# A sigmoid autoencoder on one core: two sets of PSUM banks for the last logits, and all of w issued from ScalarE's queue

## The chip, the cores and the metric

The kernel runs on one core of one Trainium2 chip. The metric is the device time of one execution in microseconds (us). Beside it stands one execution taken with the hardware profiler; its rows give the work of every engine, of the DMA queues and of the 16 DMA engines that serve the core.

## The reference

```python
# r_x: (1024, 10202) float32, sparse, ones scaled by 8;  w: (10202, 32);  b: (32,)
h = jax.nn.sigmoid(x @ w + b)        # (1024, 32)
y_pred = jax.nn.sigmoid(h @ w.T)     # (1024, 10202)
```

x is read once (41.8 MB), y is written once (41.8 MB) and w is 1.3 MB, all in float32.

## The kernel before, in words

The 1024 rows are eight tiles of 128 rows, and the 10202 columns of a tile are five chunks of up to 2048 columns (the fifth has 2010). One chunk is one load of x and one store of y, of 1 MB each. A chunk is four rounds, and a round is four blocks of 128 columns.

For each chunk TensorE turns its 16 blocks into the three `turn_ps` banks (`turn`, L312), VectorE copies every round from PSUM into `turned` (`copy_round`, L241), TensorE multiplies with w and sums in `sum_ps` (`add`, L320), and one chunk of logits of the tile before is computed into the four banks of `logit_ps` (`decode`, L338: four matmuls of 512 columns). ScalarE takes the sigmoid of these four banks in two activations of 128x1024 into `y_sb` (`probs`, L181), and issues the stores from its own queue (`store`, L170). The store of a chunk is issued just behind the first activation of the next one. After the fifth chunk of a tile `copy_quarters`, `add_quarters` (L327) and `hidden` (L195) make h out of the sums.

In the steady part the logits of a tile are computed two chunks late (`LATE = 2`), beside the turning of the next tiles. Behind the last turning seven chunks of logits are left: chunks 3 and 4 of tile 6 (counted from 0) and all five of tile 7. There is one set of logit banks, so `decode` waits until both activations of the chunk before have read it:

```python
                if not first:
                    pe.wait_ge(probs_ready, EVACS * (CHUNKS * t + c))
```

SyncE issues the loads: first four DMAs of w (`w_loads`, 256 KB each, each into 32 partitions, rows of 4 KB), then the ten loads of x of the first two tiles, and then one load as each chunk has been turned. x_sb holds ten chunks and y_sb ten more. The raw w lies in the last slots of y_sb until VectorE has transposed it: `w_rows` (L260) makes the rows that `add` needs, and the first of them stands ahead of the first `copy_round` on VectorE; `w_columns` (L266) makes those of `decode`. ScalarE's queue issues four DMAs of the bias, and after `w_padded` seven small ones of the end of w (`w_end_loads`, 60 KB and less), which the third `w_rows` needs.

Of the kernel before, what the change touches and what calls it, by code (L numbers as in the profile page):

```python
# [5 lines left out]
def rec_autoencoder(nc: bass.Bass, x: bass.AP, w: bass.AP, b: bass.AP, y: bass.AP):  # L6
# [12 lines left out]
    D = w.shape[1]  # L19
    P = 128  # L20
    G = P // D
    TILES = ROWS // P
# [3 lines left out]
    ROUNDS = BLOCKS // ROUND  # L26
# [3 lines left out]
    CHUNKS = ROUNDS // CHUNK_ROUNDS  # L30
    BANK = 512
    TURN_BANKS = 3
# [4 lines left out]
    EVACS = 2  # L37
    LATE = 2
# [6 lines left out]
    def chunk_cols(c):  # L45
        return slice(c * CHUNK, min(V, (c + 1) * CHUNK))

    ctx = ExitStack()
    with ctx:
        def sb(name, shape, dt=f32):  # L50
            return ctx.enter_context(nc.sbuf_tensor(name, shape, dt))

        def pb(name, shape):
            return ctx.enter_context(nc.psum_tensor(name, shape, f32))

        def sem(name):
            return ctx.enter_context(nc.semaphore(name))
# [7 lines left out]
        h_sb = sb("h_sb", [P, 2, P])  # L65
        bias = sb("bias", [P, 1])
# [6 lines left out]
        w_raw = y_sb[:, 2 * CHUNKS - 2:, :].rearrange("p a b -> p (a b)")[:, 0:PARTS * D * D].rearrange(  # L73
            "p (m j d) -> p m j d", j=D, d=D)

        turn_ps = [pb(f"turn_ps{i}", [P, BANK]) for i in range(TURN_BANKS)]
        sum_ps = pb("sum_ps", [P, BANK])
        logit_ps = pb("logit_ps", [P, G * BANK])

        w_padded = sem("w_padded")  # L80
        w_loaded = sem("w_loaded")
# [3 lines left out]
        bias_loaded = sem("bias_loaded")  # L85
# [5 lines left out]
        round_copied = sem("round_copied")  # L91
# [3 lines left out]
        h_ready = sem("h_ready")  # L95
        logits_ready = sem("logits_ready")
        probs_ready = sem("probs_ready")
# [5 lines left out]
        w_loads = [(w_raw[g * D:(g + 1) * D, 0:PARTS - 1, :, :].rearrange("p m j d -> p m (j d)"),  # L103
                    w[0:full, :].rearrange("(m i g j) d -> g i m (j d)", m=PARTS - 1, i=D, g=G)[g])
                   for g in range(G)]
# [3 lines left out]
        for g in range(G):  # L109
            n = min(D, V - end - g * D)  # L110
            if n > 0:
                at = g * D + end_blocks
# [5 lines left out]
        @block.sync  # L118
        def _(sp):
            def load(t, parity, c):  # L120
                cols = chunk_cols(c)
                slot = parity * CHUNKS + c
                sp.dma_start(x_sb[:, slot, 0:cols.stop - cols.start],
                             x_tiles[t, :, cols]).then_inc(x_loaded[slot], 16)

            def tile_step(t, parity):
                for c in range(CHUNKS):
                    sp.wait_ge(round_turned, ROUNDS * t + (c + 1) * CHUNK_ROUNDS)
                    load(t + 2, parity, c)

            for to, rows in w_loads:
                sp.dma_start(to, rows).then_inc(w_loaded, 16)  # L132
            for t in range(2):
                for c in range(CHUNKS):
                    load(t, t, c)
            with sp.Fori(0, (TILES - 2) // 2) as i:
                for e in range(2):
                    tile_step(2 * i + e, e)
            for slot in range(2 * CHUNKS):
                sp.wait_ge(stored[slot], 16 * TILES // 2)  # L140
# [23 lines left out]
        @block.scalar  # L164
        def _(act):
            def store(t, parity, c):
                cols = chunk_cols(c)
                slot = parity * CHUNKS + c
                act.wait_ge(probs_ready, EVACS * (CHUNKS * t + c + 1))
                act.dma_start(y_tiles[t, :, cols],  # L170
                              y_sb[:, slot, 0:cols.stop - cols.start]).then_inc(stored[slot], 16)

            def probs(t, parity, c, uses):
                slot = parity * CHUNKS + c
                if uses is not None:
                    act.wait_ge(stored[slot], 16 * uses)
                act.wait_ge(logits_ready, CHUNKS * t + c + 1)  # L177
                cols = y_sb[:, slot, :].rearrange("p (k g j) -> p g k j", g=G, j=D)
                for e in range(EVACS):
                    per = G // EVACS  # L180
                    nc.scalar.activation(  # L181
                        cols[:, e * per:(e + 1) * per, :, :],
                        logit_ps[:, e * per * BANK:(e + 1) * per * BANK].rearrange(
                            "p (g k j) -> p g k j", g=per, j=D),
                        ACT.Sigmoid).then_inc(probs_ready, 1)
                    if e == 0 and (uses is not None or c or parity):

                        if c:
                            store(t, parity, c - 1)
                        else:  # L190
                            store(t - 1, 1 - parity, CHUNKS - 1)

            def hidden(t, parity):
                act.wait_ge(sum_ready, t + 1)
                nc.scalar.activation(h_sb[:, parity, :], sum_ps[:, P:2 * P], ACT.Sigmoid,  # L195
                                     bias=bias[:, 0:1]).then_inc(h_ready, 1)

            def tile_step(t, parity, late_uses, uses):
                for c in range(CHUNKS):
                    if c == 1:  # L200
                        hidden(t - 1, 1 - parity)
                    if c < LATE:
                        probs(t - 2, parity, CHUNKS - LATE + c, late_uses)
                    else:
                        probs(t - 1, 1 - parity, c - LATE, uses)

            for g in range(G):
                act.dma_start(bias[g * D:(g + 1) * D, 0:1], b.rearrange("(d o) -> d o", o=1)).then_inc(bias_loaded, 16)
            act.wait_ge(w_padded, 1)
            for to, rows in w_end_loads:  # L210
                act.dma_start(to, rows).then_inc(w_end_loaded, 16)
            act.wait_ge(consts_ready, 1)
            nc.scalar.activation(warm[0:1, 0:1], ident[0:1, 0:1], ACT.Sigmoid)  # L213
            act.wait_ge(bias_loaded, 16 * G)
            hidden(0, 0)
            for c in range(CHUNKS - LATE):
                probs(0, 0, c, None)
            tile_step(2, 0, None, None)
            tile_step(3, 1, None, 1)
            with act.Fori(0, (TILES - 4) // 2) as i:  # L220
                tile_step(2 * i + 4, 0, i + 1, i + 1)
                tile_step(2 * i + 5, 1, i + 1, i + 2)
            last = (TILES - 1) % 2
            probs(TILES - 2, 1 - last, CHUNKS - LATE, TILES // 2 - 1)
            hidden(TILES - 1, last)
            for c in range(CHUNKS - LATE + 1, CHUNKS):
                probs(TILES - 2, 1 - last, c, TILES // 2 - 1)
            for c in range(CHUNKS):
                probs(TILES - 1, last, c, TILES // 2 - 1)
            store(TILES - 1, last, CHUNKS - 1)  # L230

        @block.vector
# [64 lines left out]
        def _(pe):  # L297
# [27 lines left out]
            def add_quarters(t):  # L325
                pe.wait_ge(quarters_copied, t + 1)
                nc.tensor.matmul(sum_ps[:, P:2 * P], same_d[:, :], quarters[:, :],  # L327
                                 start=True, stop=True).then_inc(sum_ready, 1)

            def decode(t, parity, c, first):  # L330
                if c == 0:
                    pe.wait_ge(h_ready, t + 1)
                if not first:
                    pe.wait_ge(probs_ready, EVACS * (CHUNKS * t + c))
                for g in range(G):
                    at = slice(g * D, (g + 1) * D)
                    cols = w_cols[at, c * CHUNK_BLOCKS:(c + 1) * CHUNK_BLOCKS, :].rearrange("d k j -> d (k j)")
                    ins = nc.tensor.matmul(logit_ps[:, g * BANK:(g + 1) * BANK], h_sb[at, parity, :], cols,  # L338
                                           start=True, stop=True)
                ins.then_inc(logits_ready, 1)  # L340

# [26 lines left out]
            for c in range(CHUNKS):  # L368
                chunk_step(1, 1, 1, c, False)
                if c >= LATE:  # L370
                    pe.wait_ge(w_cols_ready, 1 + (c - LATE) * CHUNK_BLOCKS // PART_BLOCKS)
                    decode(0, 0, c - LATE, c == LATE)
            pe.wait_ge(w_cols_ready, PARTS)
            with pe.Fori(0, (TILES - 2) // 2) as i:
                for e in range(2):
                    t = 2 * i + 2 + e
# [3 lines left out]
                            decode(t - 1, 1 - e, c - LATE, False)  # L380
            last = (TILES - 1) % 2
            add(TILES - 1, last, CHUNKS - 1)
            decode(TILES - 2, 1 - last, CHUNKS - LATE, False)
            add_quarters(TILES - 1)
            decode(TILES - 2, 1 - last, CHUNKS - LATE + 1, False)
            for c in range(CHUNKS):
                decode(TILES - 1, last, c, False)


# [21 lines left out]
```

## Time and profile before

| | |
|---|---|
| device time, median of 3 runs | 215.66 us (215.18 to 215.93) |
| the profiled execution's own time | 215.16 us |
| its span, first to last instruction | 213.3 us |
| TensorE, VectorE, ScalarE busy | 175.3, 113.2, 81.9 us |
| moved by DMA | 85.06 MB, a mean of 399 GB/s over the span |

The profiled execution lies 1.86 us above its span and 0.5 us under the median of the runs. An engine's busy time is a sum over stages with different limits: the kernel has a start (loads only, to about 13 us), a steady part (to about 180 us) and a tail (logits and stores only), and each has to be read by itself. The DMA share is the mean busy share of the 16 DMA engines, so that one busy engine out of 16 shows as 0.06.

### The profile page before, as it was taken

The page shows a single profiled execution, that of the slowest core. Times are in us where ns is not written, and L with a number is a line of the kernel's source. Part 1 is how long each engine was busy: PE and PEld are TensorE (multiplying, and loading weights), DVE is VectorE, ACT ScalarE, POOL GpSimd, SP SyncE. Part 2 cuts the span into 40 slices and gives each one's busy share as a digit, 9 for nine tenths or more (in the row PEclk, how much of TensorE's full clock was granted, in tenths as well). Part 3 has the DMA queues.
Part 4 walks back from the last instruction along what each step waited for, and adds up shares of the span by engine and source line. Part 5 has one row for each costly group of instructions (what it writes and reads, how often), then busy time and mean ns, then how long its engine had stood idle before and what let it go on. Part 6 is the DMA issues. An engine that isn't in the chain of part 4 may idle for free.

```text
span 213.3 us, 5610 instructions
## 1 busy us (share of the span) xinstructions
PE 175.3 (82%) x2256; PEld 118.3 (55%) x2256; DVE 113.2 (53%) x182; ACT 81.9 (38%) x90; POOL 3.0 (1%) x12
## 2 busy tenths in 40 slices
PE   0059877899999999999999999999999998356430
PEld 0057666657676776676676677767766764010000
DVE  0339899966764675467556746664665562000000
ACT  0200000035543553454355435444545453743450
POOL 5000000000000000000000000000000000000000
PEclk9999999999999999999999999999999999755555
DMA  6999999999999999999999999999999999999567
GB/s 149 274 365 424 421 419 420 424 414 422 426 425 424 420 424 427 419 425 419 432 422 430 422 425 429 422 433 419 433 422 430 420 415 416 418 416 383 227 287 308
DMA packets 12170, 85.06 MB, mean 399 GB/s; under 512 B 1599, under 2 KB 1599, under 8 KB 3966
## 3 DMA queue, kind: packets, MB, share of 16 engines
q1 hardware_dynamic: 6080, 42.84, 49.7%
q10 hardware_dynamic: 6078, 42.05, 47.5%
q8 instruction: 9, 0.15, 0.3%
q14 instruction: 3, 0.02, 0.0%
HBM read 43.09 MB, written 41.79 MB: 398 GB/s over the span
## 4 chain that ended last, share of the span: by engine, by line
PE 75%; issue 6%; ACT 5%; DMA 5%; DVE 5%; SPq 1%; ACTq 0%; DVEq 0%
PE turn_ps L312 34%; PE logit_ps L338 23%; PE sum_ps L320 17%; ACT y_sb L181 5%; DMA x_sb<-in_r_x_dram 5%; DVE turned L241 4%; SPq L132 1%; DVE w_sb L260 1%; PE sum_ps L327 1%; DVE w_cols L266 0%; ACTq L170 0%; DVE turned L245 0%; DVEq L239 0%; ACTq L177 0%; ACTq L220 0%
## 5 line engine op out<-in xcount | busy, mean ns | idle before, releaser
L241 DVE COPY turned<-turn_ps 128x512 f32<-128x512 f32 x152 | 94.6, 683 | 54.9 <-PE turn_ps L312 54.8
L181 ACT ACTIVATE y_sb<-logit_ps 128x1024 f32<-128x1024 f32 x80 | 77.6, 1022 | 87.4 <-PE logit_ps L338 87.4
L312 PE MATMUL turn_ps<-ident,x_sb 128*128 128x128 f32 (+1 forms) x640 | 86.8, 283 | 16.8 <-DMA x_sb<-in_r_x_dram 13.0
L312 PEld LDWEIGHTS turn_ps<-ident,x_sb 128*128 128x128 f32 (+1 forms) x640 | 70.0, 143 | 46.4 <-issue 35.1
L338 PE MATMUL logit_ps<-w_cols,h_sb 32*128 32x512 f32 x320 | 50.9, 708 | 13.4 <-ACT y_sb L181 13.4
L320 PE MATMUL sum_ps<-turned,w_sb 128*32 128x128 f32 (+1 forms) x1280 | 43.3, 276 | 0.5 <-ACT h_sb L195 0.5
L320 PEld LDWEIGHTS sum_ps<-turned,w_sb 128*32 128x32 f32 (+1 forms) x1280 | 32.5, 109 | 11.5 <-ACT h_sb L195 5.3
L338 PEld LDWEIGHTS logit_ps<-w_cols,h_sb 32*128 32x128 f32 x320 | 13.5, 198 | 27.5 <-ACT y_sb L181 18.0
L195 ACT ACTIVATE h_sb<-sum_ps,bias 128x128 f32<-128x128 f32 x8 | 2.9, 368 | 32.8 <-PE sum_ps L327 32.8
L260 DVE STREAM_TRANSPOSE w_sb<-y_sb 128x1024 f32<-128x1024 f32 x3 | 6.1, 2048 | 9.0 <-DMA y_sb<-in_L_rec_w_dram 9.0
L266 DVE STREAM_TRANSPOSE w_cols<-y_sb 128x1024 f32<-128x1024 f32 x3 | 5.9, 1973 | 0.0
L244 DVE COPY turned<-turn_ps 128x384 f32<-128x384 f32 x8 | 4.4, 550 | 0.0
L213 ACT ACT_TABLE_LOAD x1 | 1.3, 1283 | 5.9 <-issue 5.9
L251 DVE COPY quarters<-sum_ps 128x128 f32<-128x128 f32 x8 | 2.3, 292 | 2.3 <-PE sum_ps L320 2.0
L327 PE MATMUL sum_ps<-quarters,same_d 128*128 128x128 f32 x16 | 3.2, 281 | 0.0
L327 PEld LDWEIGHTS sum_ps<-quarters,same_d 128*128 128x128 f32 x16 | 2.4, 191 | 0.8 <-issue 0.8
L245 DVE COPY turned<-turn_ps 90x128 f32<-90x128 f32 x8 | 2.2, 278 | 0.0
L158 POOL TENSOR_SCALAR_AFFINE_SELECT same_d<-same_d 128x128 f32<-128x128 f32 x4 | 1.2, 308 | 0.6
L151 POOL MEMSET y_sb<- 128x1024 f32 x1 | 1.0, 951 | 0.3 <-POOLq L400 0.3
L153 POOL TENSOR_SCALAR_AFFINE_SELECT ident<-ident 128x128 f32<-128x128 f32 x1 | 0.3, 292 | 0.2 <-POOL ident L152 0.2
L213 ACT ACTIVATE warm<-ident 1x1 f32<-1x1 f32 x1 | 0.2, 202 | 0.0
L155 POOL MEMSET same_d<- 128x128 f32 x1 | 0.2, 204 | 0.1
(5 smaller groups left out, 0.6 us busy)
## 6 DMA issues: line engine op xcount, KB each, us to landing
x_sb<-in_r_x_dram SPq DMA_DIRECT2D x32, 1024.0 KB, 21.8
out_dram<-y_sb ACTq DMA_DIRECT2D x32, 1024.0 KB, 17.4
x_sb<-in_r_x_dram SPq DMA_DIRECT2D x8, 1005.0 KB, 24.1
out_dram<-y_sb ACTq DMA_DIRECT2D x8, 1005.0 KB, 17.2
y_sb<-in_L_rec_w_dram SPq DMA_DIRECT2D x4, 256.0 KB, 5.0
y_sb<-in_L_rec_w_dram ACTq DMA_DIRECT2D x4, 60.0 KB
bias<-in_L_rec_b_dram ACTq DMA_DIRECT2D x4, 0.1 KB, 4.7
y_sb<-in_L_rec_w_dram ACTq DMA_DIRECT2D x2, 4.0 KB
```

What stands on the lines that cost most here:

```text
L181: nc.scalar.activation(cols[:, e * per:(e + 1) * per, :, :], logit_ps[:, e * per * BANK:(e + 1) * per * BANK].rearrange("p (g k j) -> p g ...
L195: nc.scalar.activation(h_sb[:, parity, :], sum_ps[:, P:2 * P], ACT.Sigmoid, bias=bias[:, 0:1]).then_inc(h_ready, 1)
L241: nc.vector.tensor_copy(turned[:, slot, :], bank[:, :]).then_inc(round_copied, 1)
L244: nc.vector.tensor_copy(turned[:, slot, 0:whole], bank[:, 0:whole])
L245: nc.vector.tensor_copy(turned[0:LAST, slot, whole:], bank[0:LAST, whole:]).then_inc(round_copied, 1)
L251: nc.vector.tensor_copy(quarters[:, :], sum_ps[:, 0:P]).then_inc(quarters_copied, 1)
L260: nc.vector.transpose(w_sb[:, blocks, :].rearrange("p i d -> p d i"), w_raw[:, m, :, :].rearrange("p j d -> p d j")).then_inc(w_rows_ready, 1)
L266: nc.vector.transpose(w_cols[:, blocks, :].rearrange("p i j -> p j i"), w_raw[:, m, :, :]).then_inc(w_cols_ready, 1)
L312: ins = nc.tensor.transpose(bank[0:n, j * P:(j + 1) * P], x_sb[:, slot, at:at + n], ident[:, :])
L320: ins = nc.tensor.matmul(sum_ps[j * D:(j + 1) * D, 0:P], w_sb[0:n, ROUND * r + j, :], turned[0:n, (parity * ROUNDS + r) % TURNED, j * P:(j ...
L327: nc.tensor.matmul(sum_ps[:, P:2 * P], same_d[:, :], quarters[:, :], start=True, stop=True).then_inc(sum_ready, 1)
L338: ins = nc.tensor.matmul(logit_ps[:, g * BANK:(g + 1) * BANK], h_sb[at, parity, :], cols, start=True, stop=True)
```

## The change

Two things are changed.

First, the tail. The three turning banks and the sum's bank become slices of one four-bank tensor `work_ps`. Chunk 4 of tile 6 and chunks 1 and 3 of tile 7 have their logits in `work_ps`, the others in `logit_ps`, and `decode` waits for the activations of the chunk before the one before (`behind = 1`). Ahead of the first use of `work_ps` TensorE waits until the last round is copied and until `hidden` has read the sums of the last tile. On ScalarE `hidden` of the last tile now stands ahead of chunk 3 of tile 6, not behind it.

Second, the start. The four DMAs of w go from SyncE's queue to the head of ScalarE's queue, the small ones of the end of w stand behind them, and those of the bias behind these. The first DMA of SyncE's queue is now the first load of x.

```diff
-        turn_ps = [pb(f"turn_ps{i}", [P, BANK]) for i in range(TURN_BANKS)]
-        sum_ps = pb("sum_ps", [P, BANK])
+        work_ps = pb("work_ps", [P, (TURN_BANKS + 1) * BANK])
+        turn_ps = [work_ps[:, i * BANK:(i + 1) * BANK] for i in range(TURN_BANKS)]
+        sum_ps = work_ps[:, TURN_BANKS * BANK:]
         logit_ps = pb("logit_ps", [P, G * BANK])
...
-            for to, rows in w_loads:
-                sp.dma_start(to, rows).then_inc(w_loaded, 16)
...
-            for g in range(G):
-                act.dma_start(bias[g * D:(g + 1) * D, 0:1], b.rearrange("(d o) -> d o", o=1)).then_inc(bias_loaded, 16)
+            for to, rows in w_loads:
+                act.dma_start(to, rows).then_inc(w_loaded, 16)
             act.wait_ge(w_padded, 1)
             for to, rows in w_end_loads:
                 act.dma_start(to, rows).then_inc(w_end_loaded, 16)
+            for g in range(G):
+                act.dma_start(bias[g * D:(g + 1) * D, 0:1], b.rearrange("(d o) -> d o", o=1)).then_inc(bias_loaded, 16)
...
-            probs(TILES - 2, 1 - last, CHUNKS - LATE, TILES // 2 - 1)
             hidden(TILES - 1, last)
-            for c in range(CHUNKS - LATE + 1, CHUNKS):
-                probs(TILES - 2, 1 - last, c, TILES // 2 - 1)
+            probs(TILES - 2, 1 - last, CHUNKS - 2, TILES // 2 - 1)
+            probs(TILES - 2, 1 - last, CHUNKS - 1, TILES // 2 - 1, work_ps)
             for c in range(CHUNKS):
-                probs(TILES - 1, last, c, TILES // 2 - 1)
+                probs(TILES - 1, last, c, TILES // 2 - 1, work_ps if c % 2 else logit_ps)
...
-                    pe.wait_ge(probs_ready, EVACS * (CHUNKS * t + c))
+                    pe.wait_ge(probs_ready, EVACS * (CHUNKS * t + c - behind))
...
-            decode(TILES - 2, 1 - last, CHUNKS - LATE, False)
+            decode(TILES - 2, 1 - last, CHUNKS - 2, False)
             add_quarters(TILES - 1)
-            decode(TILES - 2, 1 - last, CHUNKS - LATE + 1, False)
+            pe.wait_ge(round_copied, ROUNDS * TILES)
+            pe.wait_ge(h_ready, TILES)
+            decode(TILES - 2, 1 - last, CHUNKS - 1, True, work_ps)
             for c in range(CHUNKS):
-                decode(TILES - 1, last, c, False)
+                decode(TILES - 1, last, c, False, work_ps if c % 2 else logit_ps, 1)
```

## Rows read from the trace of the kernel before

**Rows 1.** The page: busy DMA engines and their rate in 40 slices
```profile
DMA  6999999999999999999999999999999999999567
GB/s 149 274 365 424 421 419 420 424 414 422 426 425 424 420 424 427 419 425 419 432 422 430 422 425 429 422 433 419 433 422 430 420 415 416 418 416 383 227 287 308
```

**Rows 2.** Instructions of the tail in order: start, us, engine, line, operation, idle before
```profile
180.01 1.14 PE L338 MATMUL logit_ps<-w_cols,h_sb 32*128 32x512 f32 x8 [1.04 <-ACT y_sb L181]
181.08 0.49 PE L327 MATMUL sum_ps<-quarters,same_d 128*128 128x128 f32 x2
...
183.10 0.37 ACT L195 ACTIVATE h_sb<-sum_ps,bias 128x128 f32<-128x128 f32 x1
...
199.72 2.09 PE L338 MATMUL logit_ps<-w_cols,h_sb 32*128 32x512 f32 x8 [2.12 <-ACT y_sb L181]
201.94 1.02 ACT L181 ACTIVATE y_sb<-logit_ps 128x1024 f32<-128x1024 f32 x1 [2.27 <-PE logit_ps L338]
201.97 0.34 ACTq L170 DMA_DIRECT2D out_dram<-y_sb  x1
...
202.86 1.02 ACT L181 ACTIVATE y_sb<-logit_ps 128x1024 f32<-128x1024 f32 x1
...
206.17 0.34 ACTq L170 DMA_DIRECT2D out_dram<-y_sb  x1
...
208.12 0.34 ACTq L170 DMA_DIRECT2D out_dram<-y_sb  x1
```

**Rows 3.** Stretches: us, busy PE, PEld, DVE, ACT, POOL, TensorE clock, DMA share, GB/s
```profile
170.00:190.00 20.00, 14.27 (x169) 7.59 (x167) 5.32 (x10) 10.44 (x12) 0.00 (x0) 0.84 1.01 418
180.00:213.30 33.30, 13.66 (x58) 3.53 (x58) 0.00 (x0) 13.82 (x15) 0.00 (x0) 0.56 0.83 343
...
202.00:203.00 1.00, 0.00 (x0) 0.00 (x0) 0.00 (x0) 1.00 (x2) 0.00 (x0) 0.50 0.36 147
...
206.00:207.00 1.00, 0.02 (x3) 0.00 (x0) 0.00 (x0) 0.85 (x1) 0.00 (x0) 0.50 0.06 25
...
212.00:213.00 1.00, 0.00 (x0) 0.00 (x0) 0.00 (x0) 0.00 (x0) 0.00 (x0) 0.50 0.03 8
```

**Rows 4.** Stores issued at 189.34, 201.97, 206.17, 208.12: us to landing
```profile
out_dram<-y_sb ACTq DMA_DIRECT2D x1, 1005.0 KB, 10.9
...
out_dram<-y_sb ACTq DMA_DIRECT2D x1, 1024.0 KB, 5.9
...
out_dram<-y_sb ACTq DMA_DIRECT2D x1, 1024.0 KB, 4.2
out_dram<-y_sb ACTq DMA_DIRECT2D x1, 1005.0 KB, 4.8
```

**Rows 5.** The start in order of time, and the first load of x to landing
```profile
0.75 1.81 SPq L132 DMA_DIRECT2D y_sb<-in_L_rec_w_dram  x4
2.60 43.90 SPq L123 DMA_DIRECT2D x_sb<-in_r_x_dram  x19
8.95 2.00 DVE L260 STREAM_TRANSPOSE w_sb<-y_sb 128x1024 f32<-128x1024 f32 x1 [8.95 <-DMA y_sb<-in_L_rec_w_dram]
13.04 5.66 PE L312 MATMUL turn_ps<-ident,x_sb 128*128 128x128 f32 x32 [13.04 <-DMA x_sb<-in_r_x_dram]
14.17 0.69 DVE L241 COPY turned<-turn_ps 128x512 f32<-128x512 f32 x1 [3.21 <-PE turn_ps L312]
...
x_sb<-in_r_x_dram SPq DMA_DIRECT2D x1, 1024.0 KB, 10.3
```

**Rows 6.** Stretches of the start: columns as in Rows 3
```profile
3.00:4.00 1.00, 0.00 (x0) 0.00 (x0) 0.00 (x0) 0.00 (x0) 0.69 (x3) 1.00 0.95 242
...
7.00:13.00 6.00, 0.00 (x0) 0.00 (x0) 2.00 (x1) 0.38 (x2) 0.00 (x0) 1.00 1.02 299
1.40:15.30 13.90, 2.26 (x11) 2.29 (x12) 2.97 (x3) 1.49 (x2) 2.16 (x8) 1.00 0.97 281
...
13.00:40.00 27.00, 22.91 (x311) 19.38 (x312) 24.55 (x34) 0.37 (x1) 0.00 (x0) 1.00 1.01 420
```

More of the change, by code:

```diff
@@ L171, in store, with probs @@
                               y_sb[:, slot, 0:cols.stop - cols.start]).then_inc(stored[slot], 16)
-            def probs(t, parity, c, uses):
+            def probs(t, parity, c, uses, logits=logit_ps):
                 slot = parity * CHUNKS + c
@@ L182, in probs @@
                         cols[:, e * per:(e + 1) * per, :, :],
-                        logit_ps[:, e * per * BANK:(e + 1) * per * BANK].rearrange(
+                        logits[:, e * per * BANK:(e + 1) * per * BANK].rearrange(
                             "p (g k j) -> p g k j", g=per, j=D),
@@ L328, in add_quarters, with decode @@
                                  start=True, stop=True).then_inc(sum_ready, 1)
-            def decode(t, parity, c, first):
+            def decode(t, parity, c, first, logits=logit_ps, behind=0):
                 if c == 0:
@@ L337, in decode @@
                     cols = w_cols[at, c * CHUNK_BLOCKS:(c + 1) * CHUNK_BLOCKS, :].rearrange("d k j -> d (k j)")
-                    ins = nc.tensor.matmul(logit_ps[:, g * BANK:(g + 1) * BANK], h_sb[at, parity, :], cols,
+                    ins = nc.tensor.matmul(logits[:, g * BANK:(g + 1) * BANK], h_sb[at, parity, :], cols,
                                            start=True, stop=True)
```

## The prediction

> **What bounds the kernel now.** I read four views, in this order. The page's two lines of the DMA engines come first [rows 1]: the 16 engines are at 9 tenths or more from the second slice to the 36th, and at some 420 GB/s from the fourth on. So the middle of the kernel is bound by transfers, although TensorE looks as busy there. Two stretches are not filled: the start, at 149, 274 and 365 GB/s, and the last three slices, at 227 to 308.
>
> The second view is the tail in order of time [rows 2]. In its last part a chunk goes round in 4.20 us: the stores of 201.97 and of 206.17 are one round apart. Of it 2.09 us are the eight matmul passes (199.72 to 201.81), 0.13 us the way to ScalarE, and 1.94 us the two activations (201.94 to 203.88), with 0.04 us back. The engines take turns on one set of banks. This is what the chain of waits ends with, and it invites the reading that the tail is bound by the turns.
>
> The third and fourth views speak against that. The stretches [rows 3] show that in the gaps between stores the DMA share doesn't fall to zero: 0.06 in 206 to 207 us. One engine of 16 is 0.0625. So one DMA engine is still at work while fifteen have run dry. The landings of the stores [rows 4] say the same. Issue time [rows 2] plus time to landing gives, for the stores issued at 201.97, 206.17 and 208.12: 207.87, 210.37 and 212.92. They land 2.50 and 2.55 us apart, although they were issued 4.20 and 1.95 us apart. The store of 189.34 landed at 200.24, and two more lie between it and that of 201.97, so the 7.63 us between their landings are three intervals of 2.54 us. From the first load of x, landed at 2.60 + 10.3 = 12.9 us [rows 5], to the last store there are 39 loads and 40 stores, 79 transfers of 1 MB in 200.0 us: 2.53 us each. The same pace in the tail as over the whole kernel means that one engine, the slowest one, never had a pause. Its mean fellow needs 1.0486 MB / 0.420 = 2.50 us by [rows 6], so over 79 transfers it loses about 2.5 to 3 us, on top of what it had lost in the start.
>
> One check remains: does that engine wait for the store of 206.17? It landed in 4.2 us, the least of all. A transfer with nothing ahead of it costs some 0.7 us to begin (a share of 0.36 in 202 to 203 us is 16 engines busy from about 202.7, behind the issue of 201.97), 2.5 us of data, and about 0.9 us to be reported (the last bytes move just behind 212, where the share is 0.03, and the landing is at 212.92), 4.1 us in all. So at 206.9 the slow engine had just run out of the store before, to within 0.1 us. The turns have used up its backlog exactly at the end, not before.
>
> **The tail, part by part.** With two sets, the order is: logits of tile 6's chunk 3 from 180.01, quarters at 181.08 to 181.57, `hidden` for 0.37 us to about 182.0 [rows 2], and the first activation of chunk 3 at 182.0 where it was 181.28, so 0.7 us late. Then each chunk costs the larger of ScalarE's 1.94 us and TensorE's 2.09 plus a wait of about 0.06, since either works on its own set: 2.15 us if the granted clock falls to 0.50 as before (its lower level, 1.2 GHz; it fell after TensorE began to sit idle between the turns), and 1.94 if it stays at 1.00, where the same matmuls take 1.14 us [rows 2]. Seven chunks end at 182.0 + 7 x 2.15 = 197.1, or at 195.6. The last store is issued at about 197 in place of 208.12: 11 us sooner for the issue. The new waits ahead of the first use of `work_ps` (last round copied, `h_ready`) are met by 182.05; behind them on TensorE stands only the tail's own work.
>
> What is late next is the transfer. All stores now wait in the slow engine's queue, and it has as many of them as before, at 2.53 us each. It ends when it ended: 212.9. I take a gain of 0.0 for the tail; its bounds are a gain of 0.1 (the check above) and the gain if all engines share the work evenly. That one follows from [rows 3]: from 180 us on 343 x 33.3 = 11.42 MB are moved; at the 418 GB/s of the stretch that is filled they take 27.3 us and end at 207.3, landed by 208.2, a gain of 4.7 us. The nearest row is that of the landings, so I stay at its end, 0.0.
>
> The Trainium skill (Perfetto Trace Analysis, Matmuls) asks that independent groups of matmuls rotate through PSUM banks, so that the evacuation of one overlaps the next. By it the tail would gain, and the sum would be that of the volume; the landings show an end that the banks don't set.
>
> **The start, part by part.** The four DMAs of w took SyncE's queue from 0.75 to 2.56 us [rows 5]; now the first load of x is issued at 0.75, 1.85 us sooner, and w beside it. The DMA engines had begun with w at about 1.4 us anyway, so the earlier issue alone gives no more than what they lacked in the first two seconds, some 0.2 us. What counts is how fast both go together. Before, w alone moved at 242 GB/s [rows 6], since x stood behind it, against 420 for x alone. From 7 to 13 us the small loads of w's end ran beside x: 299 GB/s. Now w's 256 rows of 4 KB and the 63 of its end alternate with as many rows of x of 8 KB, if either queue gets every other packet: 1.3 + 2.6 = 3.9 MB until w is in. Before, 3.9 MB were in after 13.9 us, at 281 GB/s. At 299 they take 13.0 us, a gain of 0.9. But w's part is larger now than in the stretch from 7 to 13, so the rate lies nearer to w's own. I take half, a gain of 0.4 us, and bounds of a gain of 3.1 (a rate of 360, halfway from 299 to 420) and a loss of 2.2 us (242, w's rate for all of it: 16.1 us). The slow engine is assumed to gain as the mean does.
>
> On the compute side w lands later: 16 rows of it per DMA engine between as many of x, about 12 to 13.5 us where it was 8.95. `w_rows(0)` stands ahead of the first copy, so that copy starts at 14 to 15.5 against 14.17 [rows 5]. The first chunk of x will be there sooner, so TensorE has three banks turned by then and makes up a part. Up to 1.3 us late, at a cost of nothing: the transfers have ten loads queued at that time, and in the tail the computing is now 11 us ahead of what the stores need. Without that cover it would be 1.3 us. The end of w is needed by the third `w_rows` at 27 us and the bias by the first `hidden` at 38; both have long landed.
>
> **The sum.** 215.16 - 0.0 (tail) - 0.4 (start) = 214.8 for the profiled execution; that one lies 0.5 under the median, so 215.66 - 0.4 = 215.2 to 215.3. I say 215.2.
>
> **The rivals.** (a) The start is mixed well: w, which can't use more than 242 GB/s by itself, leaves room that x fills. For it: the 242. Against: the 299 in the stretch where both ran. Price from 0.65 up to 3.1 us, in the middle 1.6: 214.0. The Trainium skill (SBUF — State Buffer, Door 1: The DMA port swizzle) says that 32 partitions are reached through only half of the 16 ports, about 218 GB/s; the 242 agrees roughly, and by that rule x's rows could use the other half. (b) The tail is bound by the turns after all, or the engines even out: 4.7 us, 211.0. For it: the chain of waits and the DMA shares of the tail. Against: landings evenly spaced by 2.5 us. (c) Slower: x's rows, alternating with w's on each DMA engine, stand behind writes that are confined to 32 partitions, and the slow engine loses more than before. For it: 299 where both ran is well under 420. It decides from a rate under 281 GB/s over the first 3.9 MB; at 255 they take 15.3 us, 1.4 more: 217.1. (d) The moved DMAs change nothing, as the engines are the same ones: 215.6; it goes with my forecast.
>
> **How the numbers follow.** A measurement of this kernel tells 0.3% from no change, 0.65 us. The forecast with (d), within that, gets 0.40; (a) 0.29; (b) 0.11; (c) 0.20. So faster 0.40, same 0.40, slower 0.20. The range takes in all but most of (b) and the far end of (c): 212.6 (the best bound of the start) to 217.0. The likeliest case's own range is 214.9 to 216.2.
>
> **What would show it.** In the changed kernel: the last store is issued near 197 us, but lands more than 13 us later; ScalarE's activations stand 1.94 to 2.15 us apart per chunk; the DMA share is at 1.0 until about 207 and then falls over several us toward 0.06, and doesn't end at once; landings in the tail stay 2.5 us apart. In the start the first matmul comes at 8 to 10 us in place of 13.04, the first copy at 14 to 15.5, and the rate over 1.4 to 15.3 us is near 290. The prediction is wrong if the share falls at once from 1.0 to 0 near 208 (then (b)), or if 3.9 MB are in long before or after 14.8 us ((a) and (c)).

## The result: 1.2% slower, and the profile after

The changed kernel takes 218.14 us (median of 4 runs, 217.88 to 218.37) against 215.56 us before (4 runs beside it): a ratio of 1.012, 95% interval 1.0098 to 1.0141, or 2.6 us more. The profiled execution took 218.37 us, its span is 216.6. The forecast was 215.2 with a range up to 217.0, so both its direction and its range were wrong.

The page of the changed kernel, the lines that answer to [rows 1]:

```profile
DMA  6999999999999999999999999999999999999960
GB/s 191 294 275 300 419 421 422 418 423 414 424 427 418 429 421 426 422 418 425 427 425 426 428 424 428 425 423 428 427 427 420 426 411 419 418 410 421 420 269 21
```

The low rates at the beginning now last four slices, not three, and the end has changed its shape: full to the 38th slice, then nearly nothing at 21 GB/s.

The start of the changed kernel in order of time, as in [rows 5], and the four DMAs of w (issued at 0.75 to 2.4 us; the last number of such a row is the us from issue to landing):

```profile
8.43 2.79 PE L313 MATMUL work_ps<-ident,x_sb 128*128 128x128 f32 x12 [8.43 <-DMA x_sb<-in_r_x_dram]
...
15.97 2.03 DVE L261 STREAM_TRANSPOSE w_sb<-y_sb 128x1024 f32<-128x1024 f32 x1 [15.97 <-DMA y_sb<-in_L_rec_w_dram]
17.86 2.59 DVE L242 COPY turned<-work_ps 128x512 f32<-128x512 f32 x4
...
y_sb<-in_L_rec_w_dram ACTq DMA_DIRECT2D x1, 256.0 KB, 5.4
y_sb<-in_L_rec_w_dram ACTq DMA_DIRECT2D x1, 256.0 KB, 8.3
y_sb<-in_L_rec_w_dram ACTq DMA_DIRECT2D x1, 256.0 KB, 11.2
y_sb<-in_L_rec_w_dram ACTq DMA_DIRECT2D x1, 256.0 KB, 13.8
```

x is there 4.6 us sooner and w 7.0 us later. TensorE turns three banks and then stands idle until the first copy, which comes 3.7 us later than before. The next view is of stretches (columns as in [rows 3]: the last two are the share of busy DMA engines and GB/s); first the changed kernel, then the kernel before.

```profile
7.00:13.00 6.00, 2.79 (x12) 2.42 (x12) 0.00 (x0) 1.49 (x2) 0.00 (x0) 1.00 1.00 274
13.00:20.00 7.00, 1.40 (x7) 1.40 (x8) 4.02 (x5) 0.00 (x0) 0.00 (x0) 1.00 1.02 267
0.00:20.00 20.00, 4.19 (x19) 3.82 (x20) 4.02 (x5) 1.49 (x2) 3.02 (x12) 1.00 0.93 254
```

```profile
13.00:20.00 7.00, 6.96 (x67) 6.30 (x68) 5.37 (x9) 0.00 (x0) 0.00 (x0) 1.00 1.01 416
0.00:20.00 20.00, 6.96 (x67) 6.30 (x68) 7.38 (x10) 1.49 (x2) 3.02 (x12) 1.00 0.91 294
```

From 13 to 20 us the kernel before moves 416 GB/s, the changed one 267, at a share of busy DMA engines just as full. Less what they move from 13 us on (2.91 and 1.87 MB, below), the changed kernel was still ahead at 13 us, with 3.21 MB against 2.97. In 20 us they move 5.88 and 5.08 MB; 0.80 MB are 1.9 us at 420 GB/s, the larger part of the 2.6 us; from 20 us on the two run at about the same rate (418 and 422 GB/s up to 40 us), and where the rest is lost wasn't traced. What else is in the queues in these seven microseconds, the view of the DMA queues tells (queue: packets, MB, share), first of the changed kernel, then of the one before; q1 is SyncE's, q10 ScalarE's:

```profile
q1 hardware_dynamic: 200, 1.51, 80.7%
q10 hardware_dynamic: 193, 0.36, 21.0%
```

```profile
q1 hardware_dynamic: 404, 2.91, 100.8%
q10 hardware_dynamic: 3, 0.00, 0.1%
```

In the changed kernel the last of w, its end and the bias are still on their way, beside x. x gets 1.51 MB for 80.7% of the DMA engines' time, where it had got 2.91 MB for all of it: a megabyte of x took 1.5 times as much of that time.

The tail of the changed kernel, stretches and the last store (issued, then to landing):

```profile
184.04 1.14 PE L340 MATMUL logit_ps<-w_cols,h_sb 32*128 32x512 f32 x8 [1.04 <-ACT y_sb L181]
...
197.65 0.34 ACTq L170 DMA_DIRECT2D out_dram<-y_sb  x1
199.48 0.34 ACTq L170 DMA_DIRECT2D out_dram<-y_sb  x1
...
190.00:200.00 10.00, 4.59 (x36) 1.25 (x32) 0.00 (x0) 9.27 (x10) 0.00 (x0) 1.00 1.01 415
...
211.00:215.00 4.00, 0.00 (x0) 0.00 (x0) 0.00 (x0) 0.00 (x0) 0.00 (x0) 0.50 0.06 24
...
out_dram<-y_sb ACTq DMA_DIRECT2D x1, 1005.0 KB, 16.6
```

The matmuls of the tail begin 4.03 us later than in [rows 2], and yet the last store is issued 8.6 us sooner, at 199.48. It lands 16.6 us later, at 216.1. From 211 to 215 us the share is 0.06: one DMA engine of 16 works alone, at 24 GB/s, and TensorE, VectorE and ScalarE have long finished.

### The profile page after: what moved, and what is told of

Same layout as the page of the kernel before. It is cut to its first block, busy times and chain, and to the rows that moved or that the text cites. A ratio compares the mean times of both kernels' runs of the same rounds, so it can differ in the third digit from the quotient of the medians.

```text
span 216.6 us, 5611 instructions
## 1 busy us (share of the span) xinstructions
PE 173.1 (80%) x2256; PEld 118.9 (55%) x2256; DVE 113.3 (52%) x182; ACT 81.5 (38%) x90; POOL 3.0 (1%) x12
## 4 chain that ended last, share of the span: by engine, by line
PE 71%; DMA 6%; issue 6%; DVE 5%; ACT 3%; ACTq 1%; DVEq 0%
PE work_ps L313 34%; PE logit_ps L340 18%; PE work_ps L321 17%; DMA y_sb<-in_L_rec_w_dram 6%; ACT y_sb L181 3%; DVE turned L242 3%; DVE w_sb L261 2%; PE work_ps L340 1%; PE work_ps L328 1%; ACTq L208 1%; DVE w_cols L267 0%; ACTq L170 0%; ACT h_sb L195 0%; DVE turned L246 0%; DVEq L240 0%
## 5 line engine op out<-in xcount | busy, mean ns | idle before, releaser
L242 DVE COPY turned<-work_ps 128x512 f32<-128x512 f32 x152 | 94.9, 685 | 51.8 <-PE work_ps L313 51.8
L313 PE MATMUL work_ps<-ident,x_sb 128*128 128x128 f32 (+1 forms) x640 | 88.3, 286 | 19.4 <-DVE turned L242 10.9
L181 ACT ACTIVATE y_sb<-logit_ps 128x1024 f32<-128x1024 f32 x74 | 71.9, 1026 | 73.4 <-PE logit_ps L340 73.4
L313 PEld LDWEIGHTS work_ps<-ident,x_sb 128*128 128x128 f32 (+1 forms) x640 | 71.4, 145 | 49.0 <-issue 30.5
L340 PE MATMUL logit_ps<-w_cols,h_sb 32*128 32x512 f32 x296 | 43.1, 653 | 2.8 <-ACT y_sb L181 2.7
L321 PE MATMUL work_ps<-turned,w_sb 128*32 128x128 f32 (+1 forms) x1280 | 43.2, 276 | 0.5 <-ACT h_sb L195 0.5
L321 PEld LDWEIGHTS work_ps<-turned,w_sb 128*32 128x32 f32 (+1 forms) x1280 | 32.5, 109 | 11.5 <-ACT h_sb L195 5.3
L181 ACT ACTIVATE y_sb<-work_ps 128x1024 f32<-128x1024 f32 x6 | 5.9, 1050 | 0.2 <-PE work_ps L340 0.2
L340 PE MATMUL work_ps<-w_cols,h_sb 32*128 32x512 f32 x24 | 4.1, 751 | 1.2 <-ACT y_sb L181 0.7
L245 DVE COPY turned<-work_ps 128x384 f32<-128x384 f32 x8 | 4.4, 552 | 0.0
```

The costliest lines, as they stand in the source:

```text
L181: nc.scalar.activation(cols[:, e * per:(e + 1) * per, :, :], logits[:, e * per * BANK:(e + 1) * per * BANK].rearrange("p (g k j) -> p g k ...
L242: nc.vector.tensor_copy(turned[:, slot, :], bank[:, :]).then_inc(round_copied, 1)
L245: nc.vector.tensor_copy(turned[:, slot, 0:whole], bank[:, 0:whole])
L313: ins = nc.tensor.transpose(bank[0:n, j * P:(j + 1) * P], x_sb[:, slot, at:at + n], ident[:, :])
L321: ins = nc.tensor.matmul(sum_ps[j * D:(j + 1) * D, 0:P], w_sb[0:n, ROUND * r + j, :], turned[0:n, (parity * ROUNDS + r) % TURNED, j * P:(j ...
L340: ins = nc.tensor.matmul(logits[:, g * BANK:(g + 1) * BANK], h_sb[at, parity, :], cols, start=True, stop=True)
```

## The experiments

Beside each run the kernel before ran on the same chip. Ratios are to it.

**tail_only**: the changed tail with the start of before.

```diff
+            for to, rows in w_loads:
+                sp.dma_start(to, rows).then_inc(w_loaded, 16)
...
-            for to, rows in w_loads:
-                act.dma_start(to, rows).then_inc(w_loaded, 16)
```

The DMAs of the bias go back ahead of the end of w as well. This start and tail are also those of all_wide_sp, w_order_sp, the three probes, pool_many and w_four_engines, as far as nothing else is said.

> The changed kernel with the start of before: w and x from SyncE's queue, bias and end of w from ScalarE's. Theory (the end is set by the queue of the slowest DMA engine, the start alone made the change slower): the tail's two sets of banks are worth nothing, 215.2 to 215.8 us; last store issued near 196 us, landing near 213, with a DMA share of 0.06 for several us ahead of it. Rival 1 (the tail gained some us and the start lost more): 211 to 213.5 us. Rival 2 (the tail's change itself costs the 2.6 us): 218 us.

Measured 215.66 us against 215.75, ratio 0.9991 (0.9978 to 1.0003). The last store was issued at 195.63 us, 12.5 us sooner than before. The end of this kernel:

```profile
195.63 0.34 ACTq L172 DMA_DIRECT2D out_dram<-y_sb  x1
...
out_dram<-y_sb ACTq DMA_DIRECT2D x1, 1005.0 KB, 17.9
...
210.00:212.00 2.00, 0.00 (x0) 0.00 (x0) 0.00 (x0) 0.00 (x0) 0.00 (x0) 0.50 0.06 24
```

The two sets of banks let the stores go out sooner, the last one lands 17.9 us after its issue, and the time doesn't move. Rivals 1 and 2 fall: the tail neither gained nor cost.

**start_only**: the changed start with the tail of before (its diff is the part of the change that touches the issues of w and the bias).

> The kernel before with w, its end and the bias from ScalarE's queue, and the tail with one set of banks. Theory (slowest DMA engine): that engine is 2.6 us late as in the changed kernel, and computing is 3.9 us later (4.03 between the same matmuls of the tail), so that the last store would be issued at 212.0 and land 4.8 later at 216.8, against 216.1 in the changed kernel: 218.1 to 219.2 us. Rival 1 (the tail gained some us in the change): 220.5 us or more. Rival 2 (the tail's change costs it): 215.6 us.

Measured 219.04 us, ratio 1.0129 (1.009 to 1.0169); three of the four runs lie at 218.9 to 219.2, one at 217.54. So the start alone makes the whole loss. Its last two stores, in order of time and to landing, and the stretch around the issue of the first:

```profile
210.52 0.34 ACTq L168 DMA_DIRECT2D out_dram<-y_sb  x1
212.47 0.34 ACTq L168 DMA_DIRECT2D out_dram<-y_sb  x1
...
out_dram<-y_sb ACTq DMA_DIRECT2D x1, 1024.0 KB, 3.9
out_dram<-y_sb ACTq DMA_DIRECT2D x1, 1005.0 KB, 4.4
...
210.00:211.00 1.00, 0.37 (x4) 0.00 (x0) 0.00 (x0) 0.50 (x1) 0.00 (x0) 0.50 0.00 0
```

A store now lands in 3.9 us, less than the 4.2 of [rows 4]: with the computing 4 us later the single set of banks has used up the slow DMA engine's backlog ahead of the end, and from 210 to 211 us no DMA engine works (0.00). Here the new tail would be worth something: 219.04 less 218.14, 0.9 us by the medians, 0.6 by the means, with a scatter of 1.6 us in these four runs.

**w_wide_act**: the changed kernel with the first 8192 rows of w loaded by two DMAs into all 128 partitions, in place of four into 32 each. This leaves the order of w's rows permuted.

```diff
-        w_loads = [(w_raw[g * D:(g + 1) * D, 0:PARTS - 1, :, :].rearrange("p m j d -> p m (j d)"),
-                    w[0:full, :].rearrange("(m i g j) d -> g i m (j d)", m=PARTS - 1, i=D, g=G)[g])
-                   for g in range(G)]
+        w_loads = [(w_raw[:, m, :, :].rearrange("p j d -> p (j d)"),
+                    w[m * PART:(m + 1) * PART, :].rearrange("(p j) d -> p (j d)", j=D))
+                   for m in range(PARTS - 1)]
```

> The changed kernel with w's first 8192 rows loaded by two DMAs into all 128 partitions, rows of 4 KB as ever, in place of four into 32 partitions each. The rows land in another order, so the logits are those of a permuted w. Theory (the 32 partitions make w slow beside x): w's 256 rows cost the DMA engines what their bytes cost, w lands near 9 to 10 us in place of 16, and the end comes 4 to 5 us sooner than in the changed kernel: 213 to 214 us. Rival (the rows of 4 KB, or two queues at once, make it slow): 217 to 218 us.

Measured 214.08 us, ratio 0.992 (0.9904 to 0.9937), 4.1 us under the changed kernel, with the same bytes, the same rows of 4 KB, the same two queues side by side. w is in at 11.37 us:

```profile
11.37 1.97 DVE L261 STREAM_TRANSPOSE w_sb<-y_sb 128x1024 f32<-128x1024 f32 x1 [11.37 <-DMA y_sb<-in_L_rec_w_dram]
```

Two more things change with the partitions: there are two DMAs in place of four, and their pieces of 4 KB now lie next to each other in w, where they had lain 16 KB apart. No run parts these from the partitions. Against the second speaks that the rows of x, 40.8 KB apart, move at 420 GB/s.

**all_wide_sp** and **all_wide_act**: the end of w as well, one DMA of 480 columns into 128 partitions. The first has the start of before, the second that of the change. The last 90 rows of w, three small DMAs into one partition each, are left out.

```diff
+        w_end_loads = [(w_raw[:, PARTS - 1, 0:15, :].rearrange("p j d -> p (j d)"),
+                        w[full:end, :].rearrange("(p j) d -> p (j d)", j=15))]
```

> The kernel with the start of before and the tail of the change; w is loaded at the head of SyncE's queue by two DMAs into all 128 partitions (rows of 4 KB), and the end of w by one of 480 columns into all 128. The last 90 rows of w are left out, and w's order is permuted, so the output is that of another w. Theory (DMAs into few partitions are what costs the start): w is in by about 4.5 us in place of 8.9, the first load of x by 7.5 to 8 in place of 12.9, and the end comes 4 to 5 us sooner than with the tail alone: 211 to 212 us. Rival (rows of 4 KB): first load of x near 12, 215 us.

> The same loads of w into all 128 partitions, with the order of the changed kernel: w, its end and the bias from ScalarE's queue beside x from SyncE's. Theory (the queue doesn't matter once no DMA is confined to few partitions): the same time as all_wide_sp within 0.5 us, 211 to 212. Rival (two queues that alternate on each DMA engine cost by themselves): slower than all_wide_sp by 1 us or more, near 213.5.

Measured 213.22 us (ratio 0.9885, 0.9864 to 0.9905) and 213.10 us (0.988, 0.9858 to 0.9902): no difference between the queues. Both ended 1.1 us or more above the 211 to 212 expected. The start of the second:

```profile
1.40:7.00 5.60, 0.00 (x0) 0.00 (x0) 0.00 (x0) 1.49 (x2) 2.16 (x8) 1.00 0.93 336
7.00:13.00 6.00, 2.79 (x12) 2.42 (x12) 1.98 (x2) 0.00 (x0) 0.00 (x0) 1.00 1.02 425
```

425 GB/s with both queues in use, against 274 in the same stretch of the changed kernel. So two queues side by side cost nothing by themselves. DMAs into few partitions, the three left out among them, cost 215.66 - 213.22 = 2.4 us where w goes first (tail_only less all_wide_sp), and 218.14 - 213.10 = 5.0 us where it goes beside x. The difference of 2.6 us is the change. (The kernel before had medians of 215.56 to 215.76 beside these runs.)

**w_two_queues**: the DMAs of w into partitions 0 to 63 from SyncE's queue ahead of x, those into 64 to 127 from ScalarE's.

```diff
+            for to, rows in w_loads[0:2]:
+                sp.dma_start(to, rows).then_inc(w_loaded, 16)
...
-            for to, rows in w_loads:
+            for to, rows in w_loads[2:]:
                 act.dma_start(to, rows).then_inc(w_loaded, 16)
```

> The changed kernel with w split: the two DMAs into partitions 0 to 63 at the head of SyncE's queue, ahead of x, the two into 64 to 127 at the head of ScalarE's. The output is the reference's. Theory (w is slow because each of its DMAs writes into only 32 partitions): two such DMAs side by side go at up to twice 242 GB/s, w is in by about 6 us in place of 9 (before) and 16 (changed), and the slowest engine gains about 2 us on before: 213 to 214 us. Rival (w is slow because of its rows of 4 KB, or x beside it is what costs): 215.6 us if w is in by 9 us all the same.

Measured 215.34 us, ratio 0.9979 (0.9969 to 0.9988): w is in at 7.74 us, not 6, and the gain is 0.4 us, not 2. It computes the reference and is the fastest such version here, under both kernels, though by less than the 0.3% that the prediction used as a bound.

```profile
7.74 2.05 DVE L263 STREAM_TRANSPOSE w_sb<-y_sb 128x1024 f32<-128x1024 f32 x1 [7.74 <-DMA y_sb<-in_L_rec_w_dram]
```

**w_order_sp**: the kernel of tail_only, with the DMAs of w into the two halves of the partitions in turn.

```diff
+            for to, rows in w_loads[0::2] + w_loads[1::2]:
+                sp.dma_start(to, rows).then_inc(w_loaded, 16)
```

> The tail of the change with the start of before, the four DMAs of w in the order of partitions 0 to 31, 64 to 95, 32 to 63, 96 to 127. The output is the reference's. The Trainium skill (SBUF — State Buffer, Door 1: The DMA port swizzle) has partitions 0 to 63 on one half of the ports and 64 to 127 on the other. Theory (half the ports is what makes a DMA of w slow): neighbouring DMAs overlap a little on different ports, w is in 0.5 to 1.5 us sooner than at 8.5, 214.5 to 215.3. Rival (each DMA engine goes through its rows in order, so the order is worth nothing): 215.7 within 0.3.

Measured 216.29 us, ratio 1.0016 (0.9999 to 1.0032); w is in at 8.75 us. The theory, a gain, falls: the order is worth nothing. The rival's 215.7 within 0.3 isn't met either; the median is 0.6 us above the kernel before (215.69), with an interval that takes in no change.

**probes**, **probes2** and **probes3**: small loads of k partitions behind the last store of tail_only. From probes2 on each has its own semaphore, and in probes3 GpSimd writes one element behind each. Each kernel ran once, at 217.65 to 217.84 us with the added loads.

```diff
+            for n in range(11):
+                pool.wait_ge(probed[n], 16)
+                nc.gpsimd.memset(tick[0:1, n:n + 1], 0.0)
...
+            for n, k in enumerate((1, 2, 4, 6, 8, 10, 12, 13, 14, 15, 16)):
+                act.dma_start(x_sb[0:k, 0, 128 * n:128 * n + 128],
+                              x[0:k, 128 * n:128 * n + 128]).then_inc(probed[n], 16)
```

> The tail of the change with the start of before, and 16 small loads behind the last store on ScalarE's queue, of 1, 2, ... 16 partitions by 128 columns. The Trainium skill (DMA: Bandwidth & Descriptors, Why a DMA increments its semaphore by 16 and not by 1) has a DMA of k partitions run on the lowest-numbered k of the 16 engines, for k up to 16. Theory (one DMA engine is some 5 us behind the others): the loads of few partitions land near 207 to 209 us, and from one number of partitions on they land near 213; that number tells the engine. Rival (the engines are all behind together, or several are): a gradual rise.

> As probes, with a semaphore of its own for each of eleven small loads of 1, 2, 4, 6, 8, 10, 12, 13, 14, 15 and 16 partitions behind the last store, so that each one's time to landing can be read. Theory (one DMA engine is some 5 us behind): the landings step by several us at one number of partitions. [...] Rival: a gradual rise, several engines behind.

> As probes2, with GpSimd waiting for the eleven small loads in turn (1, 2, 4, 6, 8, 10, 12, 13, 14, 15, 16 partitions) and writing one element behind each, so that its instructions' starts tell the landings. Theory: GpSimd's writes come near 208 up to some number of partitions and near 213 from the next one on; the slow DMA engine lies between. Rival: a gradual rise.

The first gave no times to landing. The second gave them only for 15 and 16 partitions, which both landed near 215 us. The third, GpSimd's writes in order of time, and two stretches:

```profile
207.43 0.27 POOL L171 MEMSET tick<- 1x1 f32 x2 [202.98 <-DMA x_sb<-in_r_x_dram]
208.96 0.09 POOL L171 MEMSET tick<- 1x1 f32 x1 [1.27 <-DMA x_sb<-in_r_x_dram]
213.88 1.41 POOL L171 MEMSET tick<- 1x1 f32 x8 [4.83 <-DMA x_sb<-in_r_x_dram]
...
208.00:210.00 2.00, 0.00 (x0) 0.00 (x0) 0.00 (x0) 0.00 (x0) 0.09 (x1) 0.50 0.13 45
210.00:212.00 2.00, 0.00 (x0) 0.00 (x0) 0.00 (x0) 0.00 (x0) 0.00 (x0) 0.50 0.07 28
```

The loads of 1, 2 and 4 partitions land by 208.96 us, that of 6 by 213.88. What is behind it in GpSimd's order can't be told apart, as the writes wait for the loads in turn. By the Trainium skill (DMA: Bandwidth & Descriptors, Why a DMA increments its semaphore by 16 and not by 1) a DMA of k partitions, for k up to 16, runs on the lowest k engines; the step agrees with that, and by it the late one is the fifth or the sixth. The step is one of 4.9 us. That it is one engine and not several is shown by the share: a mean of two engines' worth (0.13) from 208 to 210 us, of one (0.07) from 210 to 212.

**pool_many**: 1024 more small instructions on the idle GpSimd, on top of tail_only.

```diff
+            for _ in range(1024):
+                step(nc.gpsimd.memset(spare[:, :], 0.0))
```

> The tail of the change with the start of before, and 1024 more small instructions on GpSimd, which is idle. Their code has to be fetched by DMA. Theory (the slowest DMA engine is the one that also fetches instructions): 64 KB more on that engine are about as much as one more transfer's share, the end comes 2 to 4 us later, 217.5 to 219.5. Rival (the fetches are spread over the engines, or ride on another one): 215.7, within 0.4.

Measured 216.87 us, ratio 1.0068 (1.0047 to 1.0088), by the medians 1.1 us above the kernel before, to which tail_only is equal. Its instruction fetches (q14, three packets in the kernel before) and the end of it:

```profile
q14 instruction: 11, 0.09, 0.1%
```

```profile
208.00:212.00 4.00, 0.00 (x0) 0.00 (x0) 0.00 (x0) 0.00 (x0) 0.00 (x0) 0.50 0.14 57
212.00:214.00 2.00, 0.00 (x0) 0.00 (x0) 0.00 (x0) 0.00 (x0) 0.00 (x0) 0.50 0.06 24
```

The 1024 instructions, with eight more packets of fetches, moved the end by 1.1 us, between the theory and its rival. From 212 to 214 us one engine is still at work (0.06), and from 208 to 212 the share is 0.14, where it is 0.09 in tail_only. That a part of the fetches rides on the late engine fits this, but no row shows which engine a packet took.

**w_four_engines**: on top of tail_only, half of w by 32 DMAs of four partitions each from ScalarE's queue.

```diff
+        w_second = [(w_raw[g * D + r:(g + 1) * D:8, 1, :, :].rearrange("p j d -> p (j d)"),
+                     w[PART:2 * PART, :].rearrange("(i g j) d -> g i (j d)", i=D, g=G)[g][r:D:8, :])
+                    for r in range(8) for g in range(G)]
```

> The tail of the change with the start of before, but half of w (its second 4096 rows) is loaded by 32 DMAs of four partitions each, eight apart, from ScalarE's queue; by the landings of probes3 a DMA of four partitions runs on DMA engines that are not the slow one. The output is the reference's. Theory (the end is the slow engine's whole queue): that engine has 8 rows of w fewer, 0.42 us each, so the end comes 2 to 3 us sooner, 212.5 to 213.7, unless the four engines, which end 4 to 5 us ahead of it, are loaded by more than that. Rival (all that counts is the mean of the engines, or the confined rows beside x cost as much again as in the changed kernel): 215.7 or more.

Measured 228.58 us, ratio 1.0606 (1.0577 to 1.0635). VectorE's second transpose shows why:

```profile
35.20 2.00 DVE L269 STREAM_TRANSPOSE w_sb<-y_sb 128x1024 f32<-128x1024 f32 x1 [19.81 <-DMA y_sb<-in_L_rec_w_dram]
...
20.00:30.00 10.00, 0.00 (x0) 0.00 (x0) 0.00 (x0) 1.49 (x2) 0.00 (x0) 0.50 1.03 330
30.00:40.00 10.00, 2.23 (x28) 1.82 (x32) 4.40 (x5) 0.00 (x0) 0.00 (x0) 0.50 1.00 343
...
214.00:218.00 4.00, 0.00 (x0) 0.00 (x0) 0.00 (x0) 0.00 (x0) 0.00 (x0) 0.50 1.01 419
...
222.00:226.00 4.00, 0.00 (x0) 0.00 (x0) 0.00 (x0) 0.00 (x0) 0.00 (x0) 0.50 0.05 22
```

The half was in only at 35.2 us, and VectorE stood still for 20 us. The transfers lost their time there and behind it: 330 and 343 GB/s in the two stretches above, and 297 from 40 to 60 us, where 84% of the DMA engines were busy. Against the 422 GB/s of the kernel before in 20 to 40 us these are 4.2 MB fewer, an estimated 10 us of the 13. The last store was issued at 212.45 us, but it wasn't late computing that took the end: it landed 13.4 us later, all DMA engines were busy up to 218 us, and from 222 us on again one alone (0.05). Whether the slow engine gained from its fewer rows of w can't be told beside so large a loss. In the changed kernel computing came 4 us late and was hidden; here it came some 20 us late, and the transfers ran short of work.

## Why the prediction was wrong, step by step

**What bounds the kernel: right, and shown.** tail_only issues its last store 12.5 us sooner and ends at the same time, with one DMA engine at work alone (0.06); probes3 shows a step of 4.9 us between loads. The evenly spaced landings of [rows 4] had said so. What the prediction took from the Trainium skill (Perfetto Trace Analysis, Matmuls) came true of the overlap, as the stores go out sooner, but the gain that it was priced at did not come.

**The tail, 0.0 us: right.** Measured ratio 0.9991 (0.9978 to 1.0003). Its detail was near too: the forecast had the last activation end at 195.6 to 197.1 us, and tail_only issues its last store at 195.63. In the changed kernel the granted clock was 1.00 through 190 to 200 us, where [rows 2] had 2.09 us a chunk and the clock 0.50, and the last stores come 1.83 us apart; the forecast was 1.94 to 2.15. The rival of a tail bound by its turns (4.7 us) had only the chain and the mean share for it.

**The start, a gain of 0.4 us: the step that failed.** It measured a loss of 2.6 us (start_only has the whole of it, tail_only nothing). I priced the mixture with a mean rate of 299 GB/s up to the first 3.9 MB. The mean over 1.4 to 15.3 us came out at 278 against the 281 of [rows 6], which by my reckoning was a loss of 0.15 us. The yardstick was wrong, since most of the loss comes later than those 3.9 MB. In the kernel before the small DMAs of ScalarE's queue are all but done by 13 us (three packets are left); in the changed one the end of w and the bias follow w, and the mixture goes on at 267 GB/s to 20 us. And w's rows themselves didn't cost less for standing beside x, but more: against DMAs into 128 partitions they cost, with the end of w, 2.4 us at the head of the queue and 5.0 beside x. From [rows 6] I could have had the direction: the 63 rows of w's end had pulled x from 420 down to a mixture of 299 for six microseconds; five times as many such rows had to keep it low for longer. The 242 GB/s that I took as w's rate was also read from a single microsecond. From 1.4 to 7 us, most of the time in which w came in, it was 209:

```profile
1.40:7.00 5.60, 0.00 (x0) 0.00 (x0) 0.00 (x0) 1.11 (x1) 2.16 (x8) 1.00 0.90 209
```

At 209 the 3.9 MB take 18.7 us, so the bound on the loss would have been 4.8 us and not 2.2, and the 2.6 would have lain inside it.

**Rival (c), slower through x's rows behind confined writes: this is the case that came**, with a chance of 0.20 and a price of 1.4 us in place of 2.6. Its own sign was hardly met: 278 GB/s, just under its 281 and far from the 255 that it was priced at, as it used the same yardstick. That the layout of w's DMAs is what costs is shown by w_wide_act (4.1 us back, 218.14 to 214.08). The bound of a loss of 2.2 us, 217.9, was just short of the 218.14, and the range of the forecast ended at 217.0.

**Rival (a), the room on the other ports: fell.** The Trainium skill (SBUF — State Buffer, Door 1: The DMA port swizzle) puts a DMA into 32 partitions at about 218 GB/s; the 209 of w from 1.4 to 7 us agrees, the 242 of its best microsecond lies 11% above. But neither both halves at once (w_two_queues, 0.4 us) nor both in turn (w_order_sp, nothing) nor x beside it filled the other half. Why not isn't shown; that each DMA engine takes its rows in order and waits for a confined one is argued only.

**Late w, at a cost of nothing: right in effect, wrong in size.** I had the first copy at 14 to 15.5 us; it came at 17.86, and the tail 4.03 us later. It was hidden all the same, for the reason given: the new tail is ahead of the stores. start_only shows the price without that cover, 0.9 us by the medians and not clear of its scatter, for 4 us of lateness; the prediction had 1.3 us for 1.3.

**What stays open** is why one DMA engine lags. Instruction fetches may account for a part (1.1 us with eight more packets); the kernel's own twelve were not tried at fewer. Open is also whether it is the confined partitions or the order in which the pieces of w are read that slows its DMAs.

## What to carry to other kernels

A DMA share of 0.06 at the end is one engine of 16 with work left. Where landings are evenly spaced while issues are not, expect nothing from issuing the stores sooner: here 12.5 us sooner gave nothing, and what moved the end was the cost of the loads at the start. Moving a DMA into few partitions from the head of a queue to another queue, beside a wide stream, didn't hide it here: price it by how long such rows stay in the queues, not by when the first of them are in. Let a DMA reach all 128 partitions where the layout allows it; here that, with 90 rows left out, was worth 2.4 to 5.0 us for 1.3 MB.

## What the runs showed of the hardware that I had not expected

Small loads at the back of a queue beside a wide stream take very long: the four DMAs of the bias, first in ScalarE's queue, took 4.7 us from issue to landing before, and behind w and its end they take 16.0 us in the changed kernel (the last number is the median us to landing):

```profile
bias<-in_L_rec_b_dram ACTq DMA_DIRECT2D x4, 0.1 KB, 16.0
```

Thirty-two DMAs of four partitions, 16 KB each and 0.5 MB in all, were in only at 35.2 us beside x. And 1024 instructions on an idle engine, which no other engine waited for, cost 1.1 us; their fetches are the likely cause, not a shown one.
